# Extracting the last pair of experts behind the preparation of the first two

### Which function is being tuned?

```python
def _L0_ffn_ref(x, Wr, W1, b1, W2, b2):
    E, F, CAP = (8, 512, 1024)
...
    logits = x_flat @ Wr
    probs = jax.nn.softmax(logits, axis=0)
    vals, idx = jax.lax.top_k(probs.T, C)
    selected = x_flat[idx]
    h = jax.nn.gelu(jnp.einsum('ecd,edf->ecf', selected, W1) + b1[:, None, :], approximate=False)
    out_e = jnp.einsum('ecf,efd->ecd', h, W2) + b2[:, None, :]
    weighted = vals[..., None] * out_e
    output = jnp.zeros_like(x_flat).at[idx.reshape(-1)].add(weighted.reshape(-1, Dd))
...
h = h + _L0_ffn_ref(_layernorm(h, axis=-1), ...)
```

### What was edited?

VectorE prepares experts 0 and 1 before it extracts the last pair, and chooses experts 6 and 7 inside the loop over experts. From there on each expert is prepared two experts ahead. GpSimd issues 48 gathers in front of the first add and the other 16 between the experts' adds. Offsets and differences of the last pair, and the ranks of its experts, lie between the first experts' matmuls on TensorE. A small copy keeps the cutoffs, whose bank is used by other work by then.

```diff
-PREPARED_AHEAD = 3
-FOUND_FIRST = 56
-FOUND_BETWEEN = 2
+PREPARED_AHEAD = 2
+LATE_PAIR = PAIRS - 1
+FOUND_FIRST = 2 * LATE_PAIR * SLOT_TILES
+FOUND_BETWEEN = (4, 4, 4, 2, 2, 0, 0, 0)
...
@@ ScalarE @@
-                if e == 0:
-                    normalise_rows(1)
                 if e % 2 == 0:
                     act.wait_ge(score_ready, e + 2)
                     act.activation(parts[:, e:e + 2, :], scores[:, e:e + 2, :], ACT.Exp).then_inc(weight_ready, 2)
+                if e == 0:
+                    copy_steps(LATE_PAIR)
+                    normalise_rows(1)
...
@@ TensorE @@
             ffn_turn(0)
-            for q in range(2):
-                ranks(E - 1, q)
             up(0)
             ffn_turn(1)
             up(1)
+            offsets(LATE_PAIR)
             down(0)
+            differences(LATE_PAIR)
             down(1)
             ffn_turn(2)
             for n in range(2, 2 * E):
                 up(n)
+                if n == 2 or n == 5:
+                    for q in range(2):
+                        ranks(2 * LATE_PAIR + n // 4, q)
                 ffn_turn(n + 1)
                 if n > 2:
                     down(n - 1)
...
@@ VectorE @@
-            extract(3)
-            prepare(0)
-            choose(6)
-            choose(7)
-            prepare(1)
+            for e in range(PREPARED_AHEAD):
+                prepare(e)
+            extract(LATE_PAIR)
             for e in range(E):
-                collect(e)
-                for g in range(2):
-                    weigh(e, g)
                 if e == 0:
-                    prepare(PREPARED_AHEAD - 1)
+                    for g in range(2):
+                        collect(e, g)
+                        weigh(e, g)
+                else:
+                    for g in range(2):
+                        collect(e, g)
+                    for g in range(2):
+                        weigh(e, g)
                 if e + PREPARED_AHEAD < E:
                     prepare(e + PREPARED_AHEAD)
+                if e < 2:
+                    choose(2 * LATE_PAIR + e)
...
@@ GpSimd @@
             n = FOUND_FIRST
             for e in range(E):
                 add(e)
-                for _ in range(FOUND_BETWEEN):
-                    if n < E * SLOT_TILES:
-                        find(n)
-                        n += 1
+                for _ in range(FOUND_BETWEEN[e]):
+                    find(n)
+                    n += 1
```

More of the change, by code:

```diff
@@ L294, in build @@
         spread = sb("spread", [P, 2, E])
+        cutoffs = sb("cutoffs", [P, E])
         spread_in = sb("spread_in", [P, 3, E])
@@ L314, in rank_bank, with steps_bank @@
             return 6 if q else 7
+        offsets_of = banks[:, 7, 4 * (L + 2):4 * (L + 2) + 10]
+        def steps_bank(pair):
+            return 7 if pair == LATE_PAIR else 1 + pair
         def sem(name):
@@ L721, in _, with copy_steps @@
             act.activation(b1_cols[:, :], banks[:, 2, 0:E * FC], ACT.Copy).then_inc(b1_ready, 1)
-            for pair in range(PAIRS):
+            def copy_steps(pair):
                 act.wait_ge(shifted_ready, pair + 1)
                 act.activation(steps[:, 4 * pair:4 * pair + 4, :].rearrange("p a b -> p (a b)"),
-                               banks[:, 1 + pair, 0:4 * (L + 2)], ACT.Copy).then_inc(steps_ready, 1)
+                               banks[:, steps_bank(pair), 0:4 * (L + 2)], ACT.Copy).then_inc(steps_ready, 1)
+            for pair in range(LATE_PAIR):
+                copy_steps(pair)
             def normalise_rows(e):
@@ L928, in offsets @@
                 pe.wait_ge(totals_ready, pair + 1)
-                into = banks[:, 0, 16 * pair:16 * pair + 10]
+                into = offsets_of
                 last = numbered[:, pair, :, :, L - 1:L].rearrange("p k (e h) a -> p h k (e a)", h=2)
@@ L942, in differences @@
                 ranked = rank[:, 4 * pair:4 * pair + 4, :]
-                into = banks[:, 1 + pair, 0:4 * (L + 2)]
+                into = banks[:, steps_bank(pair), 0:4 * (L + 2)]
                 pe.matmul(into, half["steps"], ranked.rearrange("p a b -> p (a b)"), start=True, stop=False)
@@ L955, in ranks @@
                     pe.wait_ge(row_used, 2 * e + q - 1)
+                if q and e >= 2 * LATE_PAIR:
+                    pe.wait_ge(down_copied, 2 * (e - 2 * LATE_PAIR) + 2)
                 for m in range(4):
@@ L988, in down @@
                 e, g = n // 2, n % 2
-                if n == 1:
-                    pe.wait_ge(row_used, 2 * E)
+                if n in (1, 3, 5):
+                    pe.wait_ge(row_used, 4 * LATE_PAIR + n - 1)
                 pe.wait_ge(gelu_ready, FC * (n + 1))
@@ L1003, in _ @@
                     pe.wait_ge(spread_in_ready, 2)
-                    pe.matmul(banks[:, 5, 2 * E:4 * E], cut["ones"],
+                    pe.matmul(banks[:, 0, 0:2 * E], cut["ones"],
                               spread_in[:, 1:3, :].rearrange("p a b -> p (a b)"),
@@ L1008, in _ @@
                 for e in (2 * pair, 2 * pair + 1):
-                    if e < E - 1:
-                        for q in range(2):
-                            ranks(e, q)
+                    for q in range(2):
+                        ranks(e, q)
             ffn_turn(0)
-            for q in range(2):
-                ranks(E - 1, q)
             up(0)
@@ L1332, in extract @@
                 flat = lambda a: a.rearrange("p k c l -> p (k c l)")
-                cutoff = banks[:, 5, 2 * pair:2 * pair + 2].unsqueeze(2).broadcast_to([P, 2, 2 * L])
+                cutoff = (cutoffs[:, :] if pair else banks[:, 5, 0:E])[:, 2 * pair:2 * pair + 2].unsqueeze(2).broadcast_to(
+                    [P, 2, 2 * L])
                 for kind, compare in enumerate((ALU.is_lt, ALU.is_equal)):
@@ L1350, in extract @@
                 below_in_front, equal_in_front, below_in_all = (
-                    banks[:, 0, 16 * pair + a:16 * pair + b] for a, b in ((0, 4), (4, 8), (8, 10)))
+                    offsets_of[:, a:b] for a, b in ((0, 4), (4, 8), (8, 10)))
                 left = wanted[:, pair, :].unsqueeze(2).broadcast_to([P, 2, 2])
@@ L1375, in extract @@
                     dve.tensor_copy(spread[:, :, :].rearrange("p a b -> p (a b)"),
-                                    banks[:, 5, 2 * E:4 * E]).then_inc(dve_own, own.one())
+                                    banks[:, 0, 0:2 * E]).then_inc(dve_own, own.one())
+                    dve.tensor_copy(cutoffs[:, :], banks[:, 5, 0:E]).then_inc(dve_own, own.one())
+                    dve.wait_ge(dve_own, own.all())
             def choose(e):
@@ L1444, in prepare, with collect @@
                                   ALU.subtract).then_inc(score_ready, 1)
-            def collect(e):
-                for g in range(2):
[L1449 to L1452, removed]
+            def collect(e, g):
+                dve.wait_ge(down_ready, 2 * e + g + 1)
+                dve.tensor_tensor(adds[:, e * SLOT_TILES + 4 * g:e * SLOT_TILES + 4 * g + 4, :],
+                                  banks[:, 5 + g, :].rearrange("p (m d) -> p m d", m=4),
+                                  b2_all[:, e:e + 1, :].broadcast_to([P, 4, D]), ALU.add).then_inc(down_copied, 1)
             def weigh(e, g):
@@ L1471, in _ @@
             dve.wait_ge(b1_ready, 1)
[L1472 to L1480, removed]
-            extract(3)
-            prepare(0)
-            choose(6)
-            choose(7)
-            prepare(1)
+            for pair in range(LATE_PAIR):
+                extract(pair)
+                choose(2 * pair)
+                choose(2 * pair + 1)
+            for e in range(PREPARED_AHEAD):
+                prepare(e)
+            extract(LATE_PAIR)
             for e in range(E):
-                collect(e)
-                for g in range(2):
-                    weigh(e, g)
                 if e == 0:
-                    prepare(PREPARED_AHEAD - 1)
+                    for g in range(2):
[6 more added lines that the diff above has]
+                        weigh(e, g)
                 if e + PREPARED_AHEAD < E:
                     prepare(e + PREPARED_AHEAD)
+                if e < 2:
+                    choose(2 * LATE_PAIR + e)
         @block.gpsimd
@@ L1573, in _ @@
                 add(e)
-                for _ in range(FOUND_BETWEEN):
-                    if n < E * SLOT_TILES:
-                        find(n)
-                        n += 1
+                for _ in range(FOUND_BETWEEN[e]):
+                    find(n)
+                    n += 1
+            assert n == E * SLOT_TILES
             pool.wait_ge(added, 128 * E)
```

### What does the profiler show before the change?

One profiled execution on the slowest core, in us unless ns is written; L12 is line 12 of the kernel. 1 busy time (PEld: TensorE's weight loads), 2 busy tenths in 40 slices (PEclk: granted clock), 3 DMA queues, 4 the chain that ended last, 5 costly groups with the idle time before them and its releaser, 6 DMA issues.

```text
span 656.4 us, 11723 instructions
## 1 busy us (share of the span) xinstructions
PE 395.1 (60%) x3465; PEld 314.5 (48%) x3465; DVE 468.2 (71%) x1771; ACT 281.5 (43%) x530; POOL 300.1 (46%) x207
## 2 busy tenths in 40 slices
PE   1877658778788747887840000133359999989400
PEld 1866548655487736884420000022226677767400
DVE  2699988588579987759988888888896877543100
ACT  2577730036477743004554544300046876846000
POOL 0266630035536661005530000057777878887774
PEclk9999979999998987988985555555559999998855
DMA  7379604499466810459969970001112344443332
GB/s 150 79 178 270 151 8 100 113 230 256 124 120 121 148 34 16 120 144 292 257 209 308 339 235 0 0 25 46 46 53 84 37 68 95 76 69 33 28 30 22
DMA packets 87289, 77.40 MB, mean 118 GB/s; under 512 B 15562, under 2 KB 84106, under 8 KB 86986
## 3 DMA queue, kind: packets, MB, share of 16 engines
q1 hardware_dynamic: 74986, 53.04, 33.3%
q0 software_dynamic: 11264, 8.40, 9.2%
q10 hardware_dynamic: 992, 15.37, 7.1%
HBM read 52.27 MB, written 39.39 MB: 140 GB/s over the span
## 4 chain that ended last, share of the span: by engine, by line
issue 35%; DVE 24%; POOL 18%; PE 15%; DMA 3%; ACT 2%; DVEq 1%; SPq 0%; ACTq 0%; POOLq 0%
POOL out L1563 7%; POOL small L1520 6%; PE banks L983 5%; POOL small L1541 4%; PE banks L996 4%; DVE stats L1096 3%; DVE xn L1126 3%; PE banks L785 2%; DVE xn L1280 2%; DMA out<-hid,index 1%; DMA wr_c<-in_L_ffn_Wr 1%; DVE xn L1338 1%; DVE place L1390 1%; DVE xin L1384 1%; DVE xn L1335 1%
## 5 line engine op out<-in xcount | busy, mean ns | idle before, releaser
L1551 POOL DMA_INDIRECT hid<-kept,index x64 | 66.5, 1039 | 115.1 <-issue 114.5
L1563 POOL DMA_INDIRECT out<-hid,index x64 | 102.0, 1594 | 27.5 <-issue 18.1
L1096 DVE BATCH_NORM_STATS2 stats<-hid 120x6 f32 (+1 forms) x512 | 105.2, 277 | 10.4 <-ACT hid L604 9.1
L1541 POOL TENSOR_TENSOR small<-small,powers 120x16 f32<-120x16 f32 x16 | 46.4, 2899 | 114.5 <-DVE small L1120 114.5
L785 PE MATMUL banks<-const,xt 128*120 128x128 f32 x512 | 73.4, 291 | 24.7 <-ACT xt L599 24.7
L684 ACT ACTIVATE xt<-banks 128x480 f32<-128x480 f32 x64 | 36.4, 571 | 111.4 <-PE banks L870 111.4
L785 PEld LDWEIGHTS banks<-const,xt 128*120 128x120 f32 x512 | 64.8, 194 | 31.1 <-ACT xt L599 22.5
L850 PE MATMUL banks<-xn,ring 122*120 122x128 f32 x512 | 64.2, 286 | 17.3 <-DMA xn<-s 6.8
L850 PEld LDWEIGHTS banks<-xn,ring 122*120 122x120 f32 x512 | 61.4, 198 | 20.3 <-issue 12.4
L1520 POOL TENSOR_TENSOR small<-small,powers 120x16 f32<-120x16 f32 x16 | 46.9, 2930 | 52.0 <-DVE small L1120 52.0
L996 PE MATMUL banks<-w_ring,xn 128*128 128x128 f32 x512 | 61.2, 280 | 1.8 <-DVE hid L1450 1.8
(11 more groups left out here) (199 smaller groups left out, 691.3 us busy)
## 6 DMA issues: line engine op xcount, KB each, us to landing
kept<-out ACTq DMA_DIRECT2D x1, 15008.0 KB, 50.7
xin<-in_x SPq DMA_DIRECT2D x28, 480.0 KB, 6.8
out<-hid SPq DMA_DIRECT2D x14, 960.0 KB, 10.7
ring<-toeplitz SPq DMA_DIRECT2D x44, 112.5 KB
w_ring<-in_L_ffn_W SPq DMA_DIRECT2D x16, 256.0 KB, 3.2
toeplitz<-ring SPq DMA_DIRECT2D x6, 545.0 KB, 10.3
ring<-toeplitz SPq DMA_DIRECT2D x28, 84.4 KB
ring<-toeplitz SPq DMA_DIRECT2D x28, 56.2 KB
```

Source lines behind the costliest of these rows:

```text
L1096: ins = dve.bn_stats(stats[:, slot, b, :], hid[:, bass.ds(c * HB + b, 1), :].rearrange("p a k -> p (a k)"))
L1541: pool.tensor_tensor(small[:, slot, 4, :], small[:, slot, 2, :], powers[0:L, :], ALU.pow).then_inc(rstd2_ready, 1)
L1551: pool.indirect_dma_start(found[:, n, :], None, kept, bass.IndirectOffsetOnAxis(ap=index[:, n:n + 1], axis=0)).then_inc(found_in[e], 16)
L1563: pool.indirect_dma_start(rows, bass.IndirectOffsetOnAxis(ap=index[:, n:n + 1], axis=0), adds[:, n, :], None, compute_op=ALU.add, oob_is_e ...
```

### How long did it take before?

| what | value |
|---|---|
| time, median of three runs | 663.48 us (661.13 to 669.62) |
| the profiled execution's own time | 658.16 us |
| its span | 656.4 us |
| GpSimd: 64 indirect gathers (L1551), mean of one | 1,039 ns |
| GpSimd: 64 indirect adds (L1563), mean of one | 1,594 ns |
| idle before adds, ended by the landing of the adds before | 7.3 us in 3 waits |
| idle before the first add of the second expert | 1.76 us |
| ScalarE at L755: load of a table, then the exponent | 1.28 and 0.21 us |
| VectorE at L1450, L1458 and L1463: collecting, then weighing two halves | 0.69, 0.16 and 1.29 us |

### Did it help?

Run time went up by 2.5%.

The changed kernel takes 677.98 us (median of 10 runs), the kernel before 663.2 us (median of 10 runs beside it): the ratio is 1.0251, 95% interval 1.0208 to 1.0293, so it is slower by about 16.6 us. In the ratios, runs more than 1.5% above the fastest of their kernel, a slower state with a lower granted clock, are left out: 677.6 us on average then stands against 661.0. The profiled execution took 677.72 us, its span is 675.9 us against 656.4.

A forecast was written before the change was run, and what follows sets the result against it. The loop over three engines was to bound the kernel: expert 1 at 520 us, five laps of 108, then 32 and 8, end the span at about 668 against 656.4: 12 us more, plus 1 for clock; predicted 676.5 us, range 664 to 688.

The forecast's parts named there:

- a loop through three engines: VectorE, ScalarE and TensorE, preparing two experts ahead: each weighing waits for the one before, 20.7 to 22.2 us per expert.
- Moving gathers saves little: GpSimd's queue: adds start about 10 us earlier, but those 10 us come back as gathers between experts.
- the 4 us that the prediction saw in saved waits: GpSimd's queue: one landing of 2.4 us and the 1.8 us wait at the second expert vanish.
- The lap's length: One round from statistics to weighing: 20.7 us, or 22.2 where ScalarE also computes the exponent with its table load.
- The sum as a whole: Whole span: ends at about 668 us against 656.4, 12 us more, plus 1 us for clock.
- the clock term: TensorE, pausing each lap, may lose some clock: 1 us added.
- weighing of expert 1: Start of the five laps: expert 1 weighed at about 520 us, before 527.
- tail: End of the span, after the last two experts' adds and a landing: 8 us.
- a change within 2%: Outcome for the whole kernel's time: within 2% of before, chance 0.47.
- the slowdown beyond 2%: Outcome for the whole kernel's time: slower by over 2%, chance 0.49.
- The way to the other side: Loop shorter than summed or hidden behind GpSimd's 17 to 20 us per expert: about 660 us; no separate chance given.

### Why was the prediction right, and where it was off?

**The main cause: a loop through three engines.** The prediction said that preparing an expert (VectorE's statistics of its rows) two experts ahead instead of three makes each expert's weighing wait for the weighing of the one before. That is what the runs show. VectorE can prepare expert e+2 only after it has weighed expert e; ScalarE normalises expert e+2 in front of the second gelu of expert e+1; and without that gelu TensorE can't finish expert e+1. In the changed kernel one lap of this loop, from one expert's weighing to the next, takes 21.9 to 23.3 us; before, the weighings came every 14.8 to 15.0 us. With the change kept and only the distance of three put back (the last gathers moved forward so that the last expert's rows are there), the time was 660.42 us and the ratio to before 0.9991, interval 0.9965 to 1.0018. Moving those gathers forward with the distance left at two gave 1.027, so that is not what helped. With the kernel before and only the distance cut to two, it was 684.01 us and 1.0366. The distance is necessary for the loss and enough for it.

**Moving gathers saves little.** The prediction said that GpSimd's queue holds the same 64 gathers and 64 adds whatever their order, so that starting the adds about 10 us earlier is paid back between the experts. The first add did come earlier, at 500.9 us against 508.6, with the first gather 1.9 us later. The waits for landings fell from 7.3 to 2.4 us, two landings where the prediction had counted one, but nothing of it reached the end, because GpSimd then waited 25.5 us for weighings. With the distance of three put back, extracting the last pair late brought no measurable gain (0.9991); that kernel still had three waits for landings, 7.4 us. So the 4 us that the prediction saw in saved waits were not shown. What the late extraction did bring is an earlier start of the loop: with the distance of two, expert 1 is weighed 8.4 us sooner behind the first gather than in the kernel before with only the distance cut, and the stretch from the first gather to the last add is 8.4 us shorter.

**The lap's length was summed right for one of its two branches.** The prediction summed 20.7 us through ScalarE's normalisation, gelu and copy, and 22.2 where the exponent and its table load lie in the lap. With TensorE's pauses filled so that its clock stayed up, four laps measured 20.81, 22.35, 20.81 and 22.35 us, and each product up started 0.1 us after that copy. In the changed kernel itself another branch ended last in four of the five laps: TensorE turns (transposes) the first normalised rows and does a product down before the same product up, beside ScalarE's gelu and copy. The prediction's sum has no term for this branch.

**The clock was the step that was mis-sized.** The prediction allowed 1 us for lost clock. The five laps of the changed kernel took 113.6 us, 5.6 us more than the 108.0 summed. Behind each pause of 4.5 to 5.3 us TensorE's turn took 1.11 us at a granted clock of 0.50, and the product down 4.6 to 6.0 us instead of 3.6. Over the five laps these turns and products took 12.0 us more than at 0.44 and 3.57 us each, but the laps grew by 5.6 only, since ScalarE's branch runs beside them: the lap with a product down of 6.01 us grew by 2.5 us against the same lap with the pause filled, and one with 4.64 us, in which ScalarE also had the exponent, did not grow at all. Filling four of the five pauses with 20 products that nobody reads took 4.1 us out of these laps, and the span was 4.0 us shorter. The time was then 672.34 us and the ratio 1.017 against 1.025 (each beside its own runs of the kernel before; the intervals overlap). The Trainium skill, TensorE: Matmul & The Clock Gate, section "HAM oscillation — how this bites in real kernels", tells of a kernel whose matmuls restart at the lower clock behind every wait. The trace agrees: 0.50 in the turn behind the pause, 1.00 again in the product up that ends the stretch.

**The sum as a whole, and some luck.** Predicted were 13 us more than before, which is a span of about 669 us; the span measured 675.9. Of the 6.9 us between, 4.6 are the missing part of the clock term, 1.2 a later weighing of expert 1 (it ended at 521.2 us, not 520), and 1.1 the end behind the last weighing, mostly a tail of 9.0 instead of 8.1 us. The predicted time of 676.5 us lies much nearer to the measured 677.98, because the 13 us were added to 663.48, the median of three runs, while the sum was made from an execution of 658.16. That closeness is partly luck: by the ratio the loss was 16.6 us, not 13. The prediction also held a change within 2% almost as likely (0.47) as the slowdown beyond 2% that came (0.49).

**The way to the other side** was that the loop is shorter, or hides behind GpSimd's own work. It did not: GpSimd's own pace was 17 to 20 us per expert by the prediction, and it sat idle for 2.1 to 7.6 us in front of each of the experts 2 to 6.

### What carries over to other kernels?

Before shortening the distance of a preparation, walk once round from "buffer or result released" back to itself over all engines, in program order, and add up the durations, along every branch that the walk can take: the lap divided by the experts it covers must stay below the pace of the engine that sets the end. An earlier start of that engine by itself is worth only the waits that vanish from its queue; here 7.6 us of earlier start turned into 18.6 us of later end. Where a loop leaves pauses on TensorE, sum the branch through TensorE with the slower matmuls behind each pause: what it then exceeds the other branch by is what the lap grows by.

### What did the runs show of the hardware?

The lower clock behind a pause costs a varying amount: the product down behind it took 5.82, 4.55, 5.50, 6.01 and 4.64 us in the five laps of one execution, the last four behind pauses of the same length (5.34 us). Products into an unused bank, timed to end just short of the pause's end (4.63 us of 5.3), kept the granted clock at 1.00 through the turn and the product behind it. Twice as many overshot the pause, and the time was no better than without them (ratio 1.0285). A 128 x 128 product of 4-byte numbers shows as two records and took about 0.23 us at that clock (40 products in 9.09 us).

Changing ScalarE's function between gelu and exponent put 1.5 us into a lap (22.35 against 20.81 us with the pauses filled), 1.28 of it the table load; the load back to gelu, 1.28 us again, made no lap longer by itself, as the copy behind it was done in time (in the first lap at 539.95 us, for a product up at 542.09). The Trainium skill, ScalarE: Activation LUTs, section "What ACT_TABLE_LOAD costs", measures the load itself at about 1,283 ns, and the trace agrees (1.28 us).
